# Delta rule: order of a chunk's first products and length of a loop turn; experts' last stage in two groups

**Profile.** How to read it: one execution, slowest core, us unless ns; L and a number is a source line. 1 busy time by engine, 2 the same in 40 slices (tenths; PEclk the granted TensorE clock), 3 DMA queues, 4 the chain that set the end, 5 groups by cost and what they waited for, 6 DMA issues and landing times. The chain is left out here.

```text
span 4972.3 us, 149167 instructions
## 1 busy us (share of the span) xinstructions
PE 4087.4 (82%) x66016; PEld 2717.0 (55%) x66017; DVE 2290.4 (46%) x3437; ACT 1944.8 (39%) x2842; POOL 1426.8 (29%) x1335
## 2 busy tenths in 40 slices
PE   8887698776898843988888889888888888688865
PEld 4333243323445512877777777777777777333322
DVE  4333353332311133656655666566656665333344
ACT  2223123321111122555565556555655565211122
POOL 0000000000300021655565556555555565000000
PEclk9888899887799955999999999999999999898988
DMA  2000000002301112000000000000000000100000
GB/s 113 3 0 0 2 15 0 0 0 80 116 10 38 35 53 76 8 10 10 9 8 10 10 9 8 10 10 10 7 10 10 10 8 9 55 17 17 13 15 25
DMA packets 76385, 105.41 MB, mean 21 GB/s; under 512 B 7424, under 2 KB 58432, under 8 KB 73536
## 3 DMA queue, kind: packets, MB, share of 16 engines
q1 hardware_dynamic: 65600, 74.07, 4.4%
q10 hardware_dynamic: 7168, 14.17, 0.8%
q0 software_dynamic: 3072, 8.39, 0.5%
HBM read 68.69 MB, written 27.92 MB: 19 GB/s over the span
## 5 line engine op out<-in xcount | busy, mean ns | idle before, releaser
L589 POOL MEMSET c_zeros<- 128x256 f32 x1 | 0.3, 312 | 1210.2 <-POOLq L51 1210.2
L1441 DVE TENSOR_TENSOR d_rhs_lv<-d_qk,d_ex 128x256 f32<-128x256 f32 x386 | 242.6, 681 | 0.0
L2031 PE MATMUL f_bank<-f_y,f_w 128*128 128x512 f32 x512 | 228.4, 607 | 6.7 <-DVE f_y L2067 6.4
L1096 POOL TENSOR_TENSOR d_lhs_diag<-d_kb,d_ex 128x512 f32<-128x512 f32 x65 | 147.4, 2267 | 103.3 <-ACT d_exs L1233 98.6
L2031 PEld LDWEIGHTS f_bank<-f_y,f_w 128*128 128x128 f32 x512 | 100.5, 197 | 138.3 <-issue 127.9
L410 PE MATMUL l_bank<-y,w 128*128 128x512 f32 x256 | 130.8, 676 | 51.7 <-DVE y L452 51.7
L1714 PE MATMUL d_Y<-d_rhs_diag,d_lhs_diag 64*64 64x128 f32 x2048 | 83.7, 308 | 99.0 <-issue 53.9
L132 ACT ACTIVATE l_norm_square<-l_norm_centre 128x1024 f32<-128x1024 f32 x24 | 25.4, 1057 | 356.5 <-DVE l_norm_centre L145 356.5
L1470 DVE COPY_PREDICATED d_UQ<-d_level_masks,d_Z 128x256 f32<-128x256 uint32 x256 | 99.0, 438 | 140.2 <-issue 67.7
L1130 POOL TENSOR_TENSOR d_kqG<-d_qk,d_exs 128x1024 f32<-128x1024 f32 x64 | 152.5, 2383 | 0.0
L1668 PE MATMUL d_f<-d_rows,d_pick 64*128 64x128 f32 x1584 | 117.8, 289 | 39.8 <-DVE d_qk L1416 19.2
(11 more groups left out here) (360 smaller groups left out, 10856.0 us busy)
## 6 DMA issues: line engine op xcount, KB each, us to landing
sorted_in<-c_zeros SPq DMA_DIRECT2D x1, 5248.0 KB, 27.1
c_r_in<-sorted_in SPq DMA_DIRECT2D x40, 128.0 KB, 2.0
sorted_out<-c_r_y ACTq DMA_DIRECT2D x40, 128.0 KB, 1.7
c_gate<-in_expert_gate SPq DMA_DIRECT2D x9, 512.0 KB, 13.7
c_up<-in_expert_up SPq DMA_DIRECT2D x9, 512.0 KB, 14.4
c_down<-in_expert_down SPq DMA_DIRECT2D x9, 512.0 KB, 14.9
f_mid<-mid SPq DMA_DIRECT2D x9, 512.0 KB, 4.0
d_xb<-x SPq DMA_DIRECT2D x34, 128.0 KB, 2.5
```

The costliest lines, as they stand in the source:

```text
L1096: nc.gpsimd.tensor_tensor(lhs_diag[:], kb2[p][:, c], ex[:, 4], ALU.mult)
L1441: last = nc.vector.tensor_tensor(rhs_lv[:, l, :, j].rearrange("p h (m t) -> p h m t", t=half), blocks(qk2[p][:, c, :, j], half)[:, :, :, 1 ...
L2031: mm = nc.tensor.matmul(dst[m % 2][:], w[:, k, P * m:P * m + P], y2[:, k], start=(k == 0), stop=(k == KD - 1))
```

**Old kernel.**

| quantity | value |
|---|---|
| time, median of 3 runs | 4956.14 us (4954.43 to 4956.41) |
| profiled execution, its own time | 4974.13 us |
| span of the profile | 4972.3 us |
| TensorE busy | 4087.4 us, 82% |
| VectorE busy | 2290.4 us, 46% |
| ScalarE busy | 1944.8 us, 39% |
| GpSimd busy | 1426.8 us, 29% |
| TensorE busy in 1775 to 1910 us (eight blocks of the experts' last stage) | 71.37 of 135 us, granted clock 0.56 |
| TensorE busy in 1990 to 4260 us (delta rule) | 2017.50 of 2270 us, granted clock 0.97 |

**Computes.**

```python
def _layernorm(x, axis=-1, eps=1e-05):
    m = jnp.mean(x, axis=axis, keepdims=True)
    v = jnp.var(x, axis=axis, keepdims=True)
    return (x - m) / jnp.sqrt(v + eps)
...
            def step(s, inp):
                qt, kt, vt, at, bt = inp
                s = s * at[..., None]
                u = jnp.einsum('bhd,bhdv->bhv', kt, s)
                s = s + bt[..., None, None] * (kt[..., None] * (vt - u)[..., None, :])
                out = jnp.einsum('bhdv,bhd->bhv', s, qt)
                return (s, out)
...
    x = _layernorm(x + _L0_ffn_ref(x, ...), axis=-1)
    x = _layernorm(x + _L1_attn_ref(x, ...), axis=-1)
```

**Modification.** In the experts' last stage the copy is dropped and TensorE turns the gathered tiles directly; gathers are counted by block of four tiles instead of by batch of sixteen. z and the centred block exist twice, and TensorE and VectorE turn and add block n+1 while block n is normalised; the loops are unrolled. In the delta rule the lower triangle's and level 8's products go ahead of the upper ones and no longer wait for the inverse, VectorE masks in the same order, and the four loops of the engines run four turns of eight blocks.

```diff
@@ -858,62 +855,101 @@
 
         with ExitStack() as scope:
             s3 = buffers(scope)
-            norm.allocate(scope)
-            back, tile = s3("back", [P, NT, D]), s3("back_tile", [P, 4, D])
-            z, y = s3("z", [P, KD, BLK]), s3("y", [P, KD, BLK])
+            square, std, rstd, eps = s3("norm_square", [P, KD, BLK]), s3("norm_std", [P, BLK]), s3("norm_rstd", [P, BLK]), s3("norm_eps", [P, 1])
+            back, y = s3("back", [P, NT, D]), s3("y", [P, KD, BLK])
+            z2, centre2 = ([s3(f"{w}{j}", [P, KD, BLK]) for j in range(2)] for w in ("z", "centre"))
+            BLOCKS, TILES = NB * NBLK, BLK // P
+            turn_ps, mean_ps, var_ps = bank[0:2], bank[2], bank[3]
             with nc.Block() as block:
                 @block.gpsimd
                 def _(pool):
-                    nc.gpsimd.memset(norm.eps[:], 1e-5).then_inc(eps_ready, 1)
+                    nc.gpsimd.memset(eps[:], 1e-5).then_inc(eps_ready, 1)
                     for t in range(NT):
                         nc.gpsimd.indirect_dma_start(back[:, t], None, io["sorted_out"][:, :],
-                                                     bass.IndirectOffsetOnAxis(ap=place[:, t:t + 1], axis=0)).then_inc(gathered[t // TB], 16)
+                                                     bass.IndirectOffsetOnAxis(ap=place[:, t:t + 1], axis=0)).then_inc(gathered[t // TILES], 16)
 
                 @block.sync
                 def _(sp):
-                    with sp.Fori(0, NB * NBLK) as n:
-                        sp.wait_ge(written, n + 1 + START)
-                        sp.dma_start(io["x2"][:, :, bass.ds(RES + n * BLK, BLK)], y[:]).then_inc(stored, 16)
+                    for n in range(BLOCKS):
+                        sp.wait_ge(y_done, n + 1 + START)
+                        sp.dma_start(io["x2"][:, :, RES + n * BLK:RES + n * BLK + BLK], y[:]).then_inc(stored, 16)
                     for edge in (0, RES + NB * T):
                         sp.dma_start(io["x2"][:, :, edge:edge + 2 * CH], y[:, :, 0:2 * CH]).then_inc(stored, 16)
-                    sp.wait_ge(stored, 16 * (NB * NBLK + 2) + START)
+                    sp.wait_ge(stored, 16 * (BLOCKS + 2) + START)
 
                 @block.tensor
                 def _(pe):
-                    with pe.Fori(0, NB * NBLK) as n:
-                        pe.wait_ge(y_copied, n + 1 + START)
+                    def turned_back(n):
+                        pe.wait_ge(gathered[n], 16 * TILES)
                         pe.wait_ge(z_ready, n + START)
                         for m in range(KD):
-                            for t in range(4):
-                                mm = nc.tensor.transpose(bank[m][:, P * t:P * t + P], tile[:, t, P * m:P * m + P], ident[:])
+                            for t in range(TILES):
+                                mm = nc.tensor.transpose(turn_ps[m][:, P * t:P * t + P], back[:, TILES * n + t, P * m:P * m + P], ident[:])
                         mm.then_inc(y_turned, 1)
-                        norm.tensor(pe, n, z, z_ready, n + 1, bank[2][:], bank[3][:])
+
+                    def mean(n):
+                        pe.wait_ge(z_ready, n + 1 + START)
+                        pe.wait_ge(centred, n + START)
+                        for k in range(KD):
+                            mm = nc.tensor.matmul(mean_ps[:], ones[:], z2[n % 2][:, k], start=(k == 0), stop=(k == KD - 1))
+                        mm.then_inc(mean_ready, 1)
+
+                    def variance(n):
+                        pe.wait_ge(squared, n + 1 + START)
+                        for k in range(KD):
+                            mm = nc.tensor.matmul(var_ps[:], ones[:], square[:, k], start=(k == 0), stop=(k == KD - 1))
+                        mm.then_inc(var_ready, 1)
+
+                    turned_back(0)
+                    mean(0)
+                    for n in range(BLOCKS):
+                        if n + 1 < BLOCKS:
+                            turned_back(n + 1)
+                        variance(n)
+                        if n + 1 < BLOCKS:
+                            mean(n + 1)
 
                 @block.scalar
                 def _(act):
                     act.wait_ge(eps_ready, 1 + START)
-                    for b in range(NB):
-                        act.wait_ge(gathered[b], 16 * TB)
-                        with act.Fori(0, NBLK) as i:
-                            n = i + NBLK * b
-                            act.wait_ge(y_turned, n + START)
-                            nc.scalar.copy(tile[:], back[:, bass.ds(4 * i + TB * b, 4)]).then_inc(y_copied, 1)
-                            norm.scalar(act, n, bank[3][:])
+                    for n in range(BLOCKS):
+                        act.wait_ge(centred, n + 1 + START)
+                        nc.scalar.activation(square[:], centre2[n % 2][:], ACT.Square).then_inc(squared, 1)
+                        act.wait_ge(var_ready, n + 1 + START)
+                        act.wait_ge(rstd_ready, n + START)
+                        nc.scalar.activation(std[:], var_ps[:], ACT.Sqrt, bias=eps[:]).then_inc(std_ready, 1)
 
                 @block.vector
                 def _(dve):
-                    with dve.Fori(0, NB) as b, dve.Fori(0, NBLK) as i:
-                        n = i + NBLK * b
-                        xb = batch_major(x)[:, :, bass.ds(PAD + b * (PAD + T) + i * BLK, BLK)]
+                    def residual(n):
+                        first = PAD + (n // NBLK) * (PAD + T) + (n % NBLK) * BLK
+                        xb = batch_major(x)[:, :, first:first + BLK]
                         dve.wait_ge(y_turned, n + 1 + START)
+                        dve.wait_ge(centred, max(n - 1, 0) + START)
                         for m in range(KD):
-                            last = nc.vector.tensor_tensor(z[:, m], bank[m][:], xb[:, m], ALU.add)
+                            last = nc.vector.tensor_tensor(z2[n % 2][:, m], turn_ps[m][:], xb[:, m], ALU.add)
                         last.then_inc(z_ready, 1)
+
+                    def centre(n):
+                        dve.wait_ge(mean_ready, n + 1 + START)
                         dve.wait_ge(z_ready, n + 1 + START)
+                        dve.wait_ge(y_done, max(n - 1, 0) + START)
+                        nc.vector.tensor_tensor(centre2[n % 2][:], z2[n % 2][:], mean_ps[:].unsqueeze(1).broadcast_to([P, KD, BLK]),
+                                                ALU.subtract).then_inc(centred, 1)
+
+                    residual(0)
+                    centre(0)
+                    for n in range(BLOCKS):
+                        if n + 1 < BLOCKS:
+                            residual(n + 1)
+                        dve.wait_ge(std_ready, n + 1 + START)
+                        dve.wait_ge(y_done, n + START)
+                        nc.vector.reciprocal(rstd[:], std[:]).then_inc(rstd_ready, 1)
+                        if n + 1 < BLOCKS:
+                            centre(n + 1)
+                        dve.wait_ge(rstd_ready, n + 1 + START)
                         dve.wait_ge(stored, 16 * n + START)
-                        norm.vector(dve, n, z, y[:], bank[2][:])
-                        dve.wait_ge(norm.done, n + 1 + START)
-                        dve.sem_inc(written, 1)
+                        nc.vector.tensor_tensor(y[:], centre2[n % 2][:], rstd[:].unsqueeze(1).broadcast_to([P, KD, BLK]), ALU.mult).then_inc(y_done, 1)
 
...
@@ -923,6 +959,7 @@
     NT = T // TB
     NBLOCKS = NB * NT
     CHUNKS = NBLOCKS * CB
+    TURNS = 8
     G4 = HP // 2
     LEVELS = (32, 16, 8)
     ODD = CH // 2
...
@@ -1133,9 +1170,9 @@
                 squares_q(0, 0, 0)
                 exponents(0, 0, 0, 0)
                 key_factors(0, 0, 0, 0)
-                with pool.Fori(0, NBLOCKS // 2) as i:
-                    for p in range(2):
-                        n = 2 * i + p
+                with pool.Fori(0, NBLOCKS // TURNS) as i:
+                    for turn_of in range(TURNS):
+                        n, p = TURNS * i + turn_of, turn_of % 2
                         u = n * CB
                         state_decay(u, 0)
                         first_inverse(u)
...
@@ -1456,10 +1493,10 @@
                     return mask.unsqueeze(1).broadcast_to([P, HP, CH])
 
                 def diagonals(u, c):
+                    dve.wait_ge(s["prod_l"], u + 1 + START)
+                    nc.vector.tensor_tensor(L_d[:], Y1c[:, :, 0], over_heads(lower), ALU.mult).then_inc(s["ld_sb"], 1)
                     dve.wait_ge(s["prod_d"], u + 1 + START)
                     nc.vector.tensor_tensor(U_d[:], Y0c[:, :, 0], over_heads(upper), ALU.mult).then_inc(s["ud_sb"], 1)
-                    dve.wait_ge(s["prod_l"], u + 1 + START)
-                    nc.vector.tensor_tensor(L_d[:], Y1c[:, :, 0], over_heads(lower), ALU.mult).then_inc(s["ld_sb"], 1)
                     nc.vector.tensor_tensor(UQ[:, c, :, 1], Y0c[:, :, 1], over_heads(upper_diag), ALU.mult).then_inc(s["qkt_sb"], 1)
 
```

(36 more changed lines are left out.)

**Outcome.** Change in run time: -3.4%.

| quantity | before | after |
|---|---|---|
| time, median of 4 runs | 4956.27 us | 4789.37 us (4788.18 to 4791.91) |
| ratio, with 95% interval | | 0.9664 [0.9647, 0.9681] |
| profiled execution, its own time | 4974.13 us | 4790.40 us |
| experts' last stage, from the first gather to the start of the last block's scaling, in the trace | 161.4 us | 85.0 us |
| delta rule, from the first block to the 32nd, in the trace | 2187.0 us | 2084.5 us |

The kernel is 166.9 us faster. The profiled execution of before lay 18 us above the median, so spans differ by more (183.7 us) than times do.

What follows compares the result with a forecast made beforehand. It took a block-to-block chain to bound the experts' last stage and nearly always busy TensorE the delta rule. Savings of 58 + 42 + 32 = 132 us from 4956.27 us gave 4824 us, range 4790 to 4866 us.

Steps and rivals of the forecast that it cites:

- all three mechanisms: Experts' last stage pipelined, 58 us; twelve fewer jumps back in the delta rule, 42 us; lower products first there, 32 us.
- The stage: Experts' last stage: earlier start 15 us plus seven shorter block periods 43 us, together 58 us less.
- The early start: Experts' last stage: starting on four gathered tiles instead of waiting for half of all gathers gives back 15 us.
- the ring: Experts' last stage: remaining chain from one variance to the next, 10.5 us a block instead of 16.7 us.
- the handovers: Experts' last stage: passing work between the steps of one block's chain, 1 us within the estimated 10.5 us.
- The jumps: Delta rule: sixteen turns become four, twelve jumps back fewer at about 3.5 us each, 42 us less.
- The order: Delta rule: lower triangle and level 8 fill TensorE's 0.77 us wait; 0.5 us in each of 64 chunks, 32 us.
- The strongest case against: Upper mask paces delta-rule chunks, costing 37 us; longer turns stall as often, stage keeps 16.7 us: 4993 us; slower: chance 0.02.

**Why the prediction was right and where it went wrong.**

The kernel before took 4956.27 us and the one after 4789.37 us, 166.9 us less. The prediction was 132 us less, 4824 us, and its range ended at 4790 us. The direction and all three mechanisms were right; the sizes were not. The stage was put at 58 us and gave 73.1, the longer turns at 42 and gave 47.4, the new order at 32 and gave 49.7 once the turns were long (97.1 for the two together).

**Main cause.** Two things carry the gain. The experts' last stage as a pipeline is worth 73.1 us when it is the only change. The delta rule's two edits are worth 97.1 us together, and most of that hangs on twelve jumps back of TensorE's loop that are gone: with the jumps left in, the new order alone gave 29.0 us; the longer turns alone gave 47.4 us.

**The stage, predicted at 58 us.** The early start was right (15 us predicted; 23.2 - 6.6 = 16.6 us in the traces). The step that failed was the ring: "variance (3.41 us), root, reciprocal (3.35 us), the next block's centring, its square, the next variance", put at 10.5 us a block. It took 9.0 us in the mean, 62.9 us for seven periods by the starts of the reciprocals. Two things made it shorter, about half of the difference each. The first is the handovers, put at 1 us: in a whole period of 8.31 us they are 0.07 us, each step starting on the end of the one before. (Root, centring and square, put at 1 us each, took 0.69, 1.16 and 1.06 us; the prediction's terms add up to 10.8 us, not 10.5.) The second is the variance. The 3.41 us came from one block of a stage whose mean granted clock was 0.56 and in which TensorE stood idle half of the time. In the kernel after the clock averaged 0.84, TensorE being busy for 47 of 80 us, and the variance took 2.65 us in the mean, 1.98 us in every second block. Besides, a period before was 17.0 us in the mean of the reciprocals, not 16.7, and 3.4 us more were saved between the first turn and the first reciprocal, where the copy is gone and the variance quicker.

**The jumps, predicted at 42 us.** "A jump so costs about 3.5 us" was the step that failed. It counted the idle time (3.40 against 0.77 us) and the slowness of the first product (1.98 against 1.10 us), and stopped there. But the slow clock lasts longer than that product. In the kernel before, the copy of the last inverse ended at 2407.14 us at a jump and the first squaring began at 2416.51; within a turn they were at 2339.72 and 2343.49. That is 9.37 against 3.77 us: 5.6 us by the first squaring alone. In the mean over that trace it is 9.93 us at 15 jumps against 3.89 us at 16 block ends without one. The granted clock in that trace, over the jump (the column before the last two):

```profile
2404.00:2410.00 6.00, 1.87 (x68) 1.46 (x69) 1.68 (x4) 4.43 (x6) 0.54 (x1) 0.94 0.17 49
2410.00:2414.00 4.00, 3.75 (x97) 3.64 (x99) 0.69 (x1) 0.00 (x0) 1.17 (x1) 0.50 0.02 4
2414.00:2418.00 4.00, 4.00 (x140) 3.71 (x135) 3.24 (x8) 0.62 (x2) 0.10 (x1) 0.74 0.03 8
```

By whole blocks of 128 tokens (73.9 us with a jump and 67.3 without in the kernel before, 73.1 and 67.1 in the kernel with the new stage alone) a jump cost 6.0 to 6.7 us in the old order, 72 to 80 us for twelve. With the loop of TensorE alone made longer the kernel took 4911.2 us, and with all four loops 4910.76 us, so it is TensorE that pays. The Trainium skill says in "Runtime: NRT & Kernel Launch", section "Instruction fetch mechanics", that a taken branch to code outside the small window held by the engine forces a fetch before execution goes on. The trace agrees as far as it can: TensorE has nothing to wait for in its 3.40 us, and the idle time comes at jumps; the fetch itself was not isolated.

Part of this was given back, which the prediction had at nothing. Inside the long turns blocks took 68.1 us instead of 67.3, with the old order, 22 us over 27 blocks; so the longer turns alone gave 47.4 us, close to the 42 us of the prediction by two misses that partly cancel. The same slower blocks appear when only TensorE's loop is long. Two of TensorE's idle times over the delta rule of the kernel after, in us in total, times and longest, are the idle time with no visible cause before the 64-row products and the wait for the scaled keys (`d_qk`) before it spreads the next row:

```profile
PE d_Y L1751 <- issue: 53.1, 63, 3.9
PE d_f L1705 <- DVE d_qk L1453: 49.8, 31, 2.3
```

Over the same blocks of the kernel before, the first was 112.7 us in 95 pieces and the second 17.2 us. The second wait doesn't explain the slow blocks: with the new order alone it is 33.4 us as well, and there no block without a jump took over 65.7 us. What makes these blocks slow was not found out.

**The order, predicted at 32 us.** The argument was that the lower products fill a wait of 0.77 us, that part is given back because the upper product starts later, and that 0.5 us remain in each of 64 chunks. This size is the step that failed by most: once the longer turns are in, the new order is worth 97.1 - 47.4 = 49.7 us. Where no jump is, nothing was given back. The stretch from the end of the inverse's copy to the next chunk's first squaring became shorter by 0.84 us at the end of a block and by 0.97 us in its middle (means of two traces with turns of two blocks), and the block by 1.6 to 1.8 us (65.5 against 67.1 and 67.3 us). At a jump the giving back was real, and larger than thought: there the wait is already hidden under TensorE's 3.40 us, the upper products follow the others at the low clock, and the stretch became 0.94 us longer (10.47 against 9.53 us). That takes away what the block gains in its middle: 73.1 us with the old and with the new order.

**The sum.** The prediction added the order at the same price for every chunk, so it didn't see that the number of jumps decides what the order is worth. With 15 jumps the order alone gave 29.0 us, near the 32 us predicted, but that is partly luck: it is 0.8 to 1.0 us in most chunks and a loss at the jumps. With three jumps it gave 49.7 us. Seen from the other edit, a jump costs 6.0 to 6.7 us with the old order and 7.6 us with the new one (73.1 against 65.5 us), so taking twelve away is worth more. Together the two edits gave 97.1 us where alone they gave 76.4. The prediction had 74 us for the pair.

**The strongest case against** held that the upper mask paces every chunk, so that the new order costs time, that the longer turns stall as often as before and that the stage's ring keeps 16.7 us. None of this came: the order alone made the kernel 29.0 us faster, the longer turns alone 47.4 us, and the ring took 9.0 us. Only the slower blocks inside long turns have something of the second.

**What to carry to other kernels.**

Price a jump back, or any idle time of TensorE of this kind, by comparing whole blocks with and without it, up to the point where the clock is back; the idle time and the first slow matmul were little more than half of it here. When you add up a ring for a kernel that doesn't exist yet, take short steps and handovers from the trace: here the handovers put at 1 us were 0.07 us. A duration of TensorE read in a stage in which it idles much may have been read at a low clock; here the matmuls became shorter as well as closer together. Before adding terms ask whether one edit takes away what hides the other's gain: here the two edits were worth 21 us more together than apart.

**What the hardware showed that was not expected.**

- A loop of TensorE with some 3,700 matmuls and as many weight loads a turn (59914 in 16 turns) cost 6.0 to 6.7 us at each jump back with the old order of the products and 7.6 us with the new one. Turns of four blocks instead of eight, with four more jumps, cost 36 us by the times and 33.0 us in the trace, of which the jumps themselves are 26 us. VectorE, ScalarE and GpSimd jumped back in the same kernels at no cost that could be measured (4911.2 against 4910.76 us).
- Blocks inside long turns are not all alike: within a turn of eight they took from 65.3 to 68.9 us in the kernel after, while blocks within turns of two, with the new order, all took 65.3 to 65.7 us. The cause is open.
- In the experts' last stage the granted clock went up and down between blocks (0.98, 0.60, 1.00 in windows that follow each other), and the period with it, 8.3 and 9 to 10 us.
- Jumps varied between executions: in the mean 73.9 us for a block with one in the profile of the kernel before, 73.1 in that of the kernel with the new stage, the same code in the delta rule. That is 12 us over 15 blocks, as much as two thirds of the 18 us by which the profiled execution of before was above the median; whether it is their cause was not tested.
